# A two-layer graph and mixture kernel: partial sums in memory start at zero, expert outputs come one expert later, weights go in halves

## What was changed

`totals` is filled with zeros in an earlier stage. The dense part stays in x on the chip, the sums are loaded into another buffer at the end, and GpSimd adds tiles 9 to 4 and VectorE tiles 3 to 0 to x after expert 7. The outputs of expert e are made after the first product of expert e + 1. Its gelu's rows have two places of 512 columns. Each half of the weights has its own semaphores, loads and order. The ten bias tiles are done as 4, 3 and 3. The branch on the counts is written the other way round, in both graph stages.

```diff
-    with pe.If(many > 0):
+    with pe.If(many < 1):
+        program(False)
+    with pe.Else():
         program(True)
-    with pe.Else():
-        program(False)
...
-BACK_STORES = [(6, 4), (3, 3), (1, 2), (0, 1)]
+BACK_STORES = [(8, 2), (6, 2), (4, 2), (2, 2), (1, 1), (0, 1)]
+WHO = 4
+BIAS_AT = {"start": (0, 4), FIRST: (4, 3), SPARSE[-1]: (7, 3)}
...
# stage_heads, sync
+            for t in range(0, T, NOBODY // 128):
+                rows = totals[t * P:(t + NOBODY // 128) * P].rearrange("(s p) d -> p s d", p=P)
+                sp.dma_start(rows, m.empty[0:P, :, 0:D]).then_inc(emptied, 16)
...
# stage_routed_experts, sync
-            def load_weights(e):
-                sp.wait_ge(split_low, 2 * (e - 1))
-                for to, of in m.loads(e, w1_d, w2_d):
-                    sp.dma_start(to, of).then_inc(loaded[e % 2], 16)
+            def load_weights(e, k):
+                sp.wait_ge(split_low[k], e - 1)
+                to, of = m.loads(e, w1_d, w2_d)[k]
+                sp.dma_start(to, of).then_inc(loaded[e % 2][k], 16)
...
-            sp.wait_ge(eo_out, DENSE_BEFORE["bias"] + T)
-            for rows in SPANS:
-                sp.dma_start(totals[0:N].rearrange("(t p) d -> p t d", p=P)[rows], c.x[rows]).then_inc(kept, 16)
-            take_rows(FIRST + 2)
             for e in range(FIRST + 2, EXPERTS):
-                load_weights(e)
-                if e + 1 in SPARSE:
-                    take_rows(e + 1)
+                load_weights(e, 0)
+                if e in SPARSE:
+                    take_rows(e)
+                load_weights(e, 1)
...
-                    sp.dma_start(c.x[rows, t0:t0 + n], totals[0:N].rearrange("(t p) d -> p t d", p=P)[rows, t0:t0 + n]).then_inc(reloaded[k], 16)
+                    sp.dma_start(h.rows[rows, t0:t0 + n, 0:D],
+                                 totals[0:N].rearrange("(t p) d -> p t d", p=P)[rows, t0:t0 + n]).then_inc(reloaded[k], 16)
...
# gpsimd
+            def close(t):
+                pool.wait_ge(reloaded[0 if t >= 8 else 1], 32)
+                pool.wait_ge(eo_out, DENSE_BEFORE[last] + T - t)
+                nc.gpsimd.tensor_tensor(c.x[0:P, t, :], c.x[0:P, t, :], h.rows[:, t, 0:D], ALU.add).then_inc(pool_closed, 1)
...
-            weights_low(2)
-            weights_low(3)
-            pool.wait_ge(kept, 32)
+            for e in (FIRST, FIRST + 1):
+                for k in range(2):
+                    weights_low(e, k)
+            weights_low(FIRST + 2, 0)
             for e in SPARSE:
+                if e + 3 < EXPERTS:
+                    weights_low(e + 3, 0)
                 add_results(e)
                 if e + 2 < EXPERTS:
-                    weights_low(e + 2)
+                    weights_low(e + 2, 1)
+            for t in range(T - 1, 3, -1):
+                close(t)
...
# tensor
             for e in SPARSE:
                 hidden(e)
                 if e + 1 in SPARSE:
                     turn_rows(e + 1)
-                else:
-                    hidden(e + 1, 0, AHEAD)
-                sparse_outputs(e)
+                biases(e)
+                if e > FIRST:
+                    sparse_outputs(e - 1)
+            hidden(last, 0, AHEAD)
+            sparse_outputs(last - 1)
             hidden(last, AHEAD)
             outputs(last)
...
# scalar
             for e in SPARSE:
                 take_hidden(e)
+                if e + 2 < EXPERTS:
+                    split_weights(e + 2, 0)
                 if e + 1 in SPARSE:
                     take_rows_high(e + 1)
-                else:
-                    take_hidden(e + 1, 0, AHEAD)
-                if e + 2 < EXPERTS:
-                    split_weights(e + 2)
-            take_hidden(last, AHEAD)
+                if e > FIRST:
+                    split_weights(e + 1, 1)
+            take_hidden(last)
...
# vector
-            for k in range(T):
-                t = T - 1 - k
-                v.wait_ge(reloaded[0 if t >= 8 else 1 if t >= 4 else 2], 32)
+            for t in range(T - 1, -1, -1):
                 add_weighted(last, t)
+                if t < 4:
+                    v.wait_ge(reloaded[2], 32)
+                    v.wait_ge(eo_out, DENSE_BEFORE[last] + T - t)
+                    nc.vector.tensor_tensor(c.x[0:P, t, :], c.x[0:P, t, :], h.rows[:, t, 0:D], ALU.add).then_inc(closed, 1)
```

More of the change, by code:

```diff
@@ L1993, in number_routed @@
     slot, hid, dense = {}, {}, {}
-    tiles = made = 0
+    tiles = 0
     for e in range(EXPERTS):
@@ L1997, in number_routed, with take @@
         tiles += 2 if e in SPARSE else len(HID_TILES)
-    for e in FRONT_DENSE:
[L1999 to L2008, removed]
-    for i, e in enumerate(SPARSE):
[L2010 to L2013, removed]
+    def take(kind, first, count):
+        for k in range(first, first + count):
+            slot[kind, k] = len(slot)
+    for k, e in enumerate(FRONT_DENSE + ("bias",) + BACK_DENSE):
+        dense[e] = T * k
+    for e in FRONT_DENSE:
+        take("dense", dense[e], T)
+    take("turn", 0, KC)
+    take("dense", dense["bias"] + BIAS_AT["start"][0], BIAS_AT["start"][1])
+    for i, e in enumerate(SPARSE):
+        if e + 1 in SPARSE:
+            take("turn", KC * (i + 1), KC)
+        if e in BIAS_AT:
+            take("dense", dense["bias"] + BIAS_AT[e][0], BIAS_AT[e][1])
+        if i:
+            take("out", SLOT_TILES * (i - 1), SLOT_TILES)
+    take("out", SLOT_TILES * (len(SPARSE) - 1), SLOT_TILES)
     for e in BACK_DENSE:
[L2015 to L2018, removed]
+        take("dense", dense[e], T)
     return slot, hid, dense
@@ L2057, in stage_routed_experts @@
     with ExitStack() as s:
[L2058 to L2066, removed]
+        (loaded_b, consts, zeroed, gate_split, gated, step, selected, exped, counted, weighted, hid_made, gelued, hid_high, hid_low,
+         eo_made, eo_out, turned, turn_high, turn_low, bias_split, logits_made, logits_out, stored, placed, sorted_done, taken0, taken1,
+         copied, rows_turned, y_high, y_low, out_made, result, added, pool_closed, closed) = map(c.semaphore, (
+             "loaded_b", "consts", "zeroed", "gate_split", "gated", "step", "selected", "exped", "counted", "weighted", "hid_made",
+             "gelued", "hid_high", "hid_low", "eo_made", "eo_out", "turned", "turn_high", "turn_low", "bias_split", "logits_made",
+             "logits_out", "stored", "placed", "sorted_done", "taken0", "taken1", "copied", "rows_turned", "y_high", "y_low",
+             "out_made", "result", "added", "pool_closed", "closed"))
+        taken = taken0, taken1
+        loaded = [[c.semaphore(f"loaded{par}{k}") for k in range(2)] for par in range(2)]
+        split_high, split_low = ([c.semaphore(f"split_{part}{k}") for k in range(2)] for part in ("high", "low"))
         reloaded = [c.semaphore(f"reloaded{k}") for k in range(len(RELOADS))]
@@ L2084, in hidden_tiles, with outputs_made, hidden_made, hid_column @@
             if e in SPARSE:
-                return list(enumerate([(0, 0, CAPACITY), (1, 0, CAPACITY)]))
+                return [(f, (f, hid_column(e), CAPACITY)) for f in range(2)]
             return list(enumerate(BACK_TILES_HID if e in BACK_DENSE else HID_TILES))
-        def weights_free(e):
+        def outputs_made(e):
             return (out_made, SLOT_TILES * (nth(e) + 1)) if e in SPARSE else (eo_made, DENSE_BEFORE[e] + T)
+        def hidden_made(e):
+            return HID_BEFORE[e] + (2 if e in SPARSE else len(HID_TILES))
+        def hid_column(e):
+            return CAPACITY * (nth(e) % 2)
         @block.sync
         def _(sp):
-            def load_weights(e):
-                sp.wait_ge(split_low, 2 * (e - 1))
-                for to, of in m.loads(e, w1_d, w2_d):
-                    sp.dma_start(to, of).then_inc(loaded[e % 2], 16)
+            def load_weights(e, k):
+                sp.wait_ge(split_low[k], e - 1)
+                to, of = m.loads(e, w1_d, w2_d)[k]
+                sp.dma_start(to, of).then_inc(loaded[e % 2][k], 16)
             def take_rows(e):
@@ L2125, in _ @@
                 for rows in SPANS:
-                    sp.dma_start(c.x[rows, t0:t0 + n], totals[0:N].rearrange("(t p) d -> p t d", p=P)[rows, t0:t0 + n]).then_inc(reloaded[k], 16)
+                    sp.dma_start(h.rows[rows, t0:t0 + n, 0:D],
+                                 totals[0:N].rearrange("(t p) d -> p t d", p=P)[rows, t0:t0 + n]).then_inc(reloaded[k], 16)
             sp.wait_ge(loaded_b, 16)
             for par in range(2):
-                sp.wait_ge(loaded[par], 32 * (EXPERTS // 2 - 1))
+                for k in range(2):
+                    sp.wait_ge(loaded[par][k], 16 * (EXPERTS // 2 - 1))
                 sp.wait_ge(taken[par], 16 * ((len(SPARSE) + 1 - par) // 2))
@@ L2133, in _ @@
             for t0, n in BACK_STORES:
-                sp.wait_ge(eo_out, DENSE_BEFORE[last] + T - t0)
+                if t0 >= 4:
+                    sp.wait_ge(pool_closed, T - t0)
+                else:
```

(98 more changed lines are left out.)

22 lines of the change are left out of this document (12 added, 10 removed).

## What the kernel has to compute

```python
logits = flat @ router_w                          # 1250 x 8
sel_logits, expert_idx = jax.lax.top_k(logits, 2)
weights = jax.nn.softmax(sel_logits, axis=-1)
cap = 512                                         # rows that an expert takes
expert_inputs[e, slot] = flat[token]              # up to cap rows of each expert
h = gelu(einsum('ech,ehf->ecf', expert_inputs, w1) + b1)      # 512 -> 256
out = einsum('ecf,efh->ech', h, w2) + b2                      # 256 -> 512
combined = zeros(n, 512).at[token].add(out[expert, slot] * weight)
x = x + combined
```

## Where the time went without the edit

| What | us |
|---|---|
| median of three executions | 1716.69 |
| the profiled execution, its time | 1716.71 |
| the profiled execution, its span in the trace | 1715.0 |
| TensorE busy over the span | 1524.3 |
| the last mixture in the chain of waits, from its first instruction to the end | 1515.2 to 1715.0 |
| TensorE busy in 1600 to 1620, 1620 to 1640, 1640 to 1660, 1660 to 1680 | 15.13, 16.66, 17.77, 19.55 |
| one tile of results scaled by VectorE, in the chain | 0.76 |
| two halves of a weight's low part on GpSimd, in the chain | 4.68 |

### One profiled run, no edit

The page is one execution under the profiler, slowest core; times in us unless marked ns, Lnnn a source line. Parts: engine busy times, 40 slices in busy tenths (PEclk is TensorE's granted clock), DMA queues, the critical chain, the costliest instruction groups (busy, mean ns, idle before and its releaser), DMA issues. The chain is left out here.

```text
span 1715.0 us, 21380 instructions
## 1 busy us (share of the span) xinstructions
PE 1524.3 (89%) x7082; PEld 1219.0 (71%) x7082; DVE 845.4 (49%) x1587; ACT 562.4 (33%) x1088; POOL 461.0 (27%) x464
## 2 busy tenths in 40 slices
PE   3777789969999997896998898999997999979887
PEld 1333488759989876774676675688886978668676
DVE  8888655554322335325456543254446143465563
ACT  4830221321121200443545552423322432143241
POOL 5999000221020100243112110221210500027461
PEclk9999989989999998997999899999999999989899
DMA  2042310230010001206220002411000000034766
GB/s 68 7 77 37 90 37 1 81 116 25 1 56 0 1 0 46 89 1 150 71 75 1 25 1 50 110 38 36 25 1 33 25 26 1 0 100 119 218 114 144
DMA packets 88627, 89.91 MB, mean 52 GB/s; under 512 B 47104, under 2 KB 59266, under 8 KB 88403
## 3 DMA queue, kind: packets, MB, share of 16 engines
q1 hardware_dynamic: 81168, 80.42, 16.4%
q0 software_dynamic: 7360, 8.17, 2.8%
HBM read 53.84 MB, written 30.77 MB: 49 GB/s over the span
## 5 line engine op out<-in xcount | busy, mean ns | idle before, releaser
L1700 PE MATMUL ps<-mix_split,mix_hid 128*125 128x512 f32 (+1 forms) x780 | 191.5, 405 | 13.2 <-issue 10.4
L1700 PE MATMUL ps<-graph_w,graph_xt 128*125 128x512 f32 x720 | 176.9, 404 | 16.5 <-issue 12.0
L1700 PEld LDWEIGHTS ps<-mix_split,mix_hid 128*125 128x125 f32 (+1 forms) x780 | 149.4, 192 | 50.8 <-issue 11.3
L1700 PEld LDWEIGHTS ps<-graph_w,graph_xt 128*125 128x125 f32 x720 | 136.2, 190 | 51.1 <-issue 12.2
L237 POOL TENSOR_SCALAR local_hot<-iota,lcol 125x125 bf16<-125x125 int16 x228 | 154.0, 696 | 17.7 <-POOLq L124 17.7
L254 DVE TENSOR_SCALAR code_hot<-iota,gcol 125x500 bf16<-125x500 int16 x450 | 144.9, 394 | 21.3 <-PE ps L281 20.7
L1700 PE MATMUL ps<-mix_y,mix_split 128*128 128x416 f32 (+1 forms) x792 | 153.0, 352 | 1.7 <-ACT routed_spare L2318 1.3
L1700 PEld LDWEIGHTS ps<-mix_y,mix_split 128*128 128x128 f32 x792 | 148.1, 188 | 5.0 <-ACT routed_spare L2318 1.6
L1508 PE MATMUL ps<-attention_probs,attention_v 125*128 125x250 f32 (+3 forms) x352 | 132.3, 459 | 0.5
L281 PE MATMUL ps<-code_hot,local_hot 125*125 125x500 bf16 x450 | 116.8, 401 | 5.2 <-DVE code_hot L254 5.0
L1561 ACT ACTIVATE attention_probs<-ps 125x250 f32<-125x250 f32 (+3 forms) x176 | 74.1, 431 | 99.5 <-PE ps L1494 54.1
(11 more groups left out here) (401 smaller groups left out, 2470.0 us busy)
## 6 DMA issues: line engine op xcount, KB each, us to landing
mix_raw<-in_L_ffn_W SPq DMA_DIRECT2D x16, 512.0 KB
mix_raw<-in_L_ffn_w SPq DMA_DIRECT2D x16, 512.0 KB, 5.3
adj<-counts SPq DMA_DIRECT2D x25, 218.8 KB
adj<-turned_counts SPq DMA_DIRECT2D x1, 5468.8 KB
sorted_rows<-attention_empty SPq DMA_DIRECT2D x10, 521.0 KB, 7.4
routed_taken<-sorted_rows SPq DMA_DIRECT2D x5, 1042.0 KB, 7.3
turned_counts<-graph_other SPq DMA_DIRECT2D x20, 218.8 KB
first_nat<-in_L_gnn_Ws_neigh SPq DMA_DIRECT2D x3, 1024.0 KB
```

Of the source, the lines that this page charges most:

```text
L1700: ins = nc.tensor.matmul(ps, l, r, start=(k == 0), stop=(k == len(pairs) - 1))
```

## On the chip

The edit saved 0.75% of the run time.

| | before | after |
|---|---|---|
| median, us | 1716.69 | 1701.39 |
| executions, us | 5, 1713.7 to 1718.47 | 5, 1698.58 to 1705.81 |
| ratio of the times, 95% interval | | 0.9925, [0.9909, 0.9941] |
| the profiled execution: time, span | 1716.71, 1715.0 | 1698.58, 1696.8 |
| from the last mixture's first matmul to the end | 199.0 | 193.1 |

What follows compares the result with a forecast made beforehand. The last mixture was taken as bound by a loop of four adds, their landing and the next expert's outputs. 1716.7 - 6.2 + 0.5 - 2 = 1709.0 us; predicted 1708.5 us, range 1701 to 1715.

Steps and rivals of the forecast that it cites:

- the branch: Start of both graph stages: turning the branch on the counts gains 2 us in the sum.
- the last mixture: Last mixture: four shorter periods give 6.2 us net of the late start; the tail costs about 0.5 us.
- The term that was mis-sized: Before the first graph matmul, TensorE idle 11.98 us: 3 us counted for a jump over the unused program.
- The 1 us given back in layer 1: Layer 1: the jump now stands before the last transposes and costs 1 us there.
- The first add: Last mixture: first indirect add near 1611, 3 us later, behind expert 3's first product and one more GpSimd weight half.
- The period of the adds: Last mixture: 15 us by estimate against 17.3 us; four periods give 9.2 us back.
- The loop that was named: Last mixture, one result buffer: four issues 1.86 us apart, last landing 6.86 us, about 1 us for VectorE's first tile.
- The tail: After the last adds: GpSimd's six additions, 7.6 us, replace 6.00 us of matmuls and an addition; about 0.5 us longer.

Runs made afterwards that it cites:

- a second profile: The changed kernel run again with no edit, in a later series: 1701.69 us, median of 4, ratio 0.9907 to the kernel before.

## Afterwards

### Why the prediction was right, and what it had wrong

The forecast was 1708.5 us, a gain of about 8 us, within 1701 to 1715 us; the time was 1701.39 us. The direction held, and the time lies 0.4 us inside the range. The size was half of what came, and the step that fell short is the branch. The rest, the last mixture, came out in sum by luck.

**The main cause.** The branch turned alone, in the old kernel, took it from 1716.8 us to 1708.6 us: 8.2 us of the 15.3 us. Put back alone in the changed kernel it cost 5.2 us, 1706.6 against 1701.4 us. Before, TensorE's sequencer had to jump over the unused program at the start of each layer's graph product, with nothing queued to hide it in layer 0: that jump took 6.53 us, and TensorE began 7.28 us after VectorE. After, the branch falls through in 0.09 us and TensorE begins 0.85 us after VectorE. The traces give 6.4 us for this alone, and a wait of 1.39 us ahead of layer 1's product is gone too.

**The term that was mis-sized.** The forecast counted 3 us for the jump out of an idle time of 11.98 us, and put the rest down to the stage change and the register load. The jump alone took 6.53 us, which stands in the trace of before under its source line; the rest of the idle time was 5.45 us, of which the register load and its arithmetic took about 0.6 us (from 357.9 to the branch at 358.5). What made it twice the 3 us was missing altogether: a 1 MB weight load issued at the same moment. With this load held back until after the first product, the jump took 3.31 us, close to the forecast's 3 us. There the first of two packets of instructions ran about 1 us into the jump, and with the load beside it about 4 us into it, when the load was nearly done. This is one run, and its time, 1713.3 us, lies within the old kernel's spread.

**The 1 us given back in layer 1.** Not seen. The jump that now closes the used program takes 3.47 us there, but it began when TensorE still had 4 us of matmuls to do, and no gap followed.

**The first add.** The forecast had it 3 us later in the stage. It came 7.6 us later (99.6 against 92.0 us into the mixture; 98.0 in a second profile, and 95.6 us with the branch put back, which leaves this stage as it is), because expert 2's outputs stand behind the whole product of expert 3; made at once, they brought the first add at 84.8 us. That product's 24 matmuls took 8.63 us here against 5.7 to 5.8 us of others, at a granted clock of 0.64 from 1588 to 1597, so at the lower level of 1.2 GHz for most of that time; TensorE had waited 0.44, 1.62 and 0.74 us ahead of it. In the two other profiles it took 7.11 and 5.81 us behind the same waits, so they don't decide it. Of the 3.9 us between the earliest and the latest of these first adds 2.8 us are this product, at a lower granted clock. The earliest comes 3.6 us later than before, near the forecast's 3 us.

**The period of the adds.** Forecast 15 us against 17.3 us, measured 14.3 us. The loop that was named is four adds, their landing and the first tile of the next results. Its terms give 13.4 us and not 15: from the first issue to the fourth are three steps of 1.86 us, and with 6.86 and 1 us that makes 13.4. And this loop bound neither kernel. Before, VectorE's 15 waits ahead of tiles of results, 11.9 us, were all for TensorE and none for a landing; each first tile began at least 3.0 us after the landing would have been over, taking 6.86 us for it. After, it waited for a landing once, ahead of the last period's results, for 1.13 us (1.47 and 0.95 us in the two other profiles); that period was the shortest, 12.6 us.

What set the period before was another chain. GpSimd made both low halves of a later expert's weights right behind the adds, 5.26 us, just as VectorE had to make the low part of the gelu's rows. VectorE's two subtractions, about 0.7 us each otherwise, took 5.26 us together, and TensorE began the outputs 0.1 us after they ended. Timeline, all engines, before, 1646 to 1657:

```profile
1649.17 5.26 POOL L2144 TENSOR_TENSOR mix_split<-mix_raw,mix_split 128x1024 fp32r<-128x1024 f32 x2
...
1650.34 5.26 DVE L2417 TENSOR_TENSOR mix_hid<-routed_spare,mix_hid 128x512 fp32r<-128x512 f32 x2 [3.44 <-ACT mix_hid L2324]
...
1655.70 1.53 PE L1700 MATMUL ps<-mix_split,mix_hid 128*128 128x512 f32 x5 [2.23 <-issue]
```

With the outputs at once and both halves behind the adds the period was 17.6 us; with the first half of the weights made one expert sooner, but still behind the adds, it was 15.8 us and the kernel 6.7 us faster (1695.8 against 1702.4 us; 5.2 us by the ratios to before, 0.9881 and 0.9911, as they ran in two series). Half of that difference in the periods, 3.6 of 7.2 us, is what TensorE waited less for VectorE's low part; the other half is TensorE's own matmuls at a higher granted clock. Which part of the changed kernel's order gives its 14.3 us isn't shown: making the outputs at once with one weight half less ahead of the adds lengthened the period by 1.1 to 1.5 us, and even the changed kernel's longest period, 16.7 us, holds a subtraction of VectorE that took 4.59 us beside GpSimd's pair. The Trainium skill, "SBUF — State Buffer", section "Who interferes with whom", states that "only the shared port pair causes contention, and it's an exclusive lock"; the traces agree: a single subtraction of VectorE beside GpSimd's pair took 6.03 us in the kernel with both halves behind the adds and 4.59 us in the changed kernel, and ended 0.6 us after the pair in both.

**The tail.** Forecast 0.5 us longer, measured 1.6 us shorter (36.2 against 37.8 us). The forecast had GpSimd's six additions cost more than the matmuls and the addition that they replace. They cost less: from the reload's end to the end it was 11.0 us against 14.7 us, since TensorE's last matmuls no longer wait for the reload. The adds and their landing took 1.2 us less, the start of the reload 1.0 us and the reload itself 2.3 us more (11.67 against 9.41 us).

**The sum.** Mixture forecast 5.7 us, measured 5.9 us in the profiles, from terms that all were off and cancelled: 7.6 us lost at the first add, 11.8 us gained in the periods, 1.6 us in the tail. That agreement is luck. With the branch alone put back the kernel kept 10.2 us of its gain, so between 6 and 10 us are the mixture's, and the split between it and the branch isn't known closer than 3 us: the granted clock's drops fall differently in each execution (3.5 us in the attention stage between the two profiles, on equal work).

**A part of the change costs time.** With each expert's outputs made at once again, and GpSimd's weight half moved from ahead of the adds to behind them, the kernel took 1695.8 us, 5.6 us less than the whole change, and its mixture 184.6 us instead of 193.1 us. With the outputs at once and both weight halves behind the adds, as in the kernel before, it took 1702.4 us, 15.7 us below before with the branch's share in it. That is no more than 0.7 us from the whole change in the same series (1701.7 us), so the late outputs and the new order of weights together brought nothing here that can be told from the spread. What is left of the mixture's gain is then the first add, 84.8 us into the mixture instead of 92.0 us, with the wait for the store of x gone. The zeroed memory was not run without the halved weights and the split bias, so their shares stay open.

### What to carry to other kernels

A branch between two long programs should fall through into the one that runs, and its jump should stand where the engine has work queued; look the branch up by its source line in the trace, since idle time marked as issue doesn't name it. When a loop's stages are staggered to overlap, count what the stagger delays at the loop's start against what it saves per turn: here 13 to 15 us at the start outweighed at most 1.5 us in each of four periods. Place GpSimd's tensor work by what VectorE does at that moment, not only by when its result is needed.

### What the runs showed of the hardware

A jump taken by TensorE's sequencer over the unused one of two long programs took 3.28 to 3.89 us in fourteen cases in eight profiles without a 1 MB load beside it, and 6.47 and 6.53 us in the two cases with such a load issued at the same time; a branch not taken took 0.09 us. By source line 2463 of the kernel with the outputs at once and both weight halves behind the adds, VectorE's subtraction of one tile (ns, min/median/max):

```profile
L2463 DVE TENSOR_TENSOR mix_hid<-routed_spare,mix_hid x12: 583/686/6033, 1584.9 to 1662.9; 128x512 fp32r<-128x512 f32 x10, 128x416 fp32r<-128x416 f32 x2
```

One instruction of 0.69 us took 6.03 us, longer than the two GpSimd instructions beside it together (5.23 us). Its row begins 0.24 us before theirs and ends 0.6 us after them, so it waited through both.
